# A state-space mixer with a feed-forward layer: products with the prior chunks taken through kept C·B tables, one pair later

## The chip, the cores and the metric

The kernel runs on the eight cores of one Trainium2 chip. Each core computes 128 of the 1,024 output rows and reads all weights; the cores exchange nothing. The metric is the device time of the slowest core, in microseconds (us). Below, DVE is VectorE, ACT ScalarE, POOL GpSimd, PE TensorE, PEld its weight loads, and SP the engine that issues the DMAs.

## The reference

The input is `x` of 2 x 512 x 512. A Mamba-2 mixer, a layer norm over `x + mixer(x)`, a feed-forward layer and a second layer norm follow each other. What matters here is the mixer, with 128 heads of 64 channels, 8 groups with their own B and C (128 wide), and chunks of 128 tokens:

```
proj = x @ in_proj_w.T                     # gate, hBC (hs, B, C), dt
hBC  = silu(causal_conv4(hBC) + conv_b)
xch  = hs * dt;  A_cum = cumsum(dt * A) in each chunk
Y_diag = (C . B) * L @ xch                 # inside a chunk, L = exp(segsum(A_dt))
states = B^T (decay * xch)                 # one per chunk
Y_off  = C . (decayed sum of the earlier chunks' states) * exp(A_cum)
y = Y_diag + Y_off + hs * D;  g = y * silu(gate)
out = rmsnorm per group(g) * norm_w @ out_proj_w.T
```

The feed-forward weights are `base + mean|w - base| * sign(w - base)`, so that a mean over each of three weight matrices is taken first.

## The kernel before

A core owns one chunk and sees 512 columns of tokens: three prior chunks (zeros where there are none) and, last, its own. Every fp32 product with a weight is made of three fp32r products (`mm3`, lines 61 to 65): each weight tile is split into a high part by ScalarE (`split_hi`, line 309) and a low part by GpSimd (`split_lo`, line 745).

**Units.** The mixer's main loop runs over 72 units `m`: eight of B and C (one a group), then 64 pairs of heads, `j = m - 8`. Eight pairs are a group, four pairs a quad. For a pair, TensorE projects the 128 channels of 512 tokens (`project`, line 813), ScalarE applies the first tap (`tap3`, 320), VectorE three more (`conv_taps`, 493), ScalarE silu in place (`silu`, 326), TensorE transposes the four chunks (`to_tokens`, 846), VectorE scales them by dt and decay and makes the skip part (`by_token`, 528), and TensorE makes the products of the pair (`pair`, 876): three that sum the prior chunks' `b_tok^T x` into the state of the pair, and two with the scores of the own chunk, one a head.

**Prior chunks.** In the first eight units the three prior chunks of B are transposed and kept as `b_tok` (`b_copy`, 339), and C·B of the own chunk goes masked into `cb` (`cb_masked`, 505). After a quad, ScalarE copies the states out of PSUM (`state_copy`, 356), TensorE multiplies them with C (`from_state`, 896), and VectorE scales the result (`add_off`, 549); beside it `add_skip` (542) adds the own chunk's part. GpSimd adds both and multiplies with the gate (`gated`, 755), TensorE transposes (`transpose_gated`, 902), ScalarE and VectorE split the result (`gT_split_hi`, 372, `gT_split_lo`, 558), and `project_out` (909) multiplies it with the output weights, eight pairs after their own.

**Scores.** For the next group the cumulated decays of 16 heads are broadcast by a 1 MB DMA (`load_cum`, 246). VectorE subtracts in two halves (`diffs`, 511), ScalarE applies relu and exp to all 16 heads (`exp_scores`, 344), VectorE multiplies with C·B in two halves (`weigh_scores`, 520). Exp needs another table of ScalarE than silu, so each group has two table loads.

**Beside it.** In 48 of the steps VectorE takes the difference of a pair of feed-forward weights (`f_difference`, 584), and ScalarE one step later its absolute sum and sign (`distance`, 381).

**Order.** Each engine's program is written out in the order of the units, with semaphores between engines; there is no planner. ScalarE's step is lines 438 to 473, VectorE's 651 to 694, GpSimd's 790 to 802, TensorE's 929 to 957. TensorE projects unit `m + 1` in step `m`, ScalarE splits the weights of `m + 2`. All loads are issued by SP in one queue (283 to 305), each ahead of its use by as many steps as there are buffers; a wait there holds back all that follows.

## Time and profile before

| | |
|---|---|
| median of three runs | 587.88 us (585.81 to 602.03) |
| the profiled execution | 587.66 us, span of its slowest core 585.9 us |
| spans of the eight cores | 579.0 to 585.9 us |
| PE busy, PEld busy | 494.0 us (84%), 401.2 us (68%) |
| DVE busy | 449.3 us (77%) |
| ACT busy | 394.6 us (67%) |
| POOL busy | 352.2 us (60%) |
| DMA | 98.9 MB, 169 GB/s on average |
| DMAs, size and median landing | weight tile 512 KB, 5.5 us; score rows 1,024 KB, 6.1 us; output weights 256 KB, 4.6 us; first feed-forward loads 448 KB |
| mean granted TensorE clock, core 0 | 0.937 |

The first pair's products begin 82 us into the span and the last pair's end at 491 us; the feed-forward layer begins at 518. A row of a timeline gives the start in us from the span's start, the time in us that the merged instructions took, the engine and line, and in brackets how long the engine had been idle and which instruction released it. Ends of matmuls are modelled, so starts say more than durations there. The granted clock is the share of TensorE's full clock (1.00 is 2.4 GHz, 0.50 is 1.2 GHz). The rows follow after the change.

### The profile page before, as it was taken

The page shows a single profiled execution, that of the slowest core. Times are in us where ns is not written, and L with a number is a line of the kernel's source. Part 1 is how long each engine was busy: PE and PEld are TensorE (multiplying, and loading weights), DVE is VectorE, ACT ScalarE, POOL GpSimd, SP SyncE. Part 2 cuts the span into 40 slices and gives each one's busy share as a digit, 9 for nine tenths or more (in the row PEclk, how much of TensorE's full clock was granted, in tenths as well). Part 3 has the DMA queues.
Part 4 walks back from the last instruction along what each step waited for, and adds up shares of the span by engine and source line. Part 5 has one row for each costly group of instructions (what it writes and reads, how often), then busy time and mean ns, then how long its engine had stood idle before and what let it go on. Part 6 is the DMA issues. An engine that isn't in the chain of part 4 may idle for free. (4 is left out here: it accounts for less than half of the span.)

```text
span 585.9 us, 7652 instructions; the slowest of 8 cores (579.0 to 585.9 us)
## 1 busy us (share of the span) xinstructions
PE 494.0 (84%) x2551; PEld 401.2 (68%) x2551; DVE 449.3 (77%) x688; ACT 394.6 (67%) x686; POOL 352.2 (60%) x216
## 2 busy tenths in 40 slices
PE   2859698989998999899899989989998997357626
PEld 1648577768786878688687868768786886245524
DVE  2398659977968797798769788876977577699994
ACT  3836855596778768786966887696879644434441
POOL 1434254639774765778487658738774865457661
PEclk9988989999998999999899999998999999759758
DMA  8327443556646665675576557665652515534510
GB/s 213 116 75 249 144 141 100 199 192 190 194 164 224 193 205 177 213 246 172 194 198 205 206 180 215 200 239 166 201 197 75 167 55 153 171 125 134 181 63 18
DMA packets 35926, 98.91 MB, mean 169 GB/s; under 512 B 3760, under 2 KB 10288, under 8 KB 34864
## 3 DMA queue, kind: packets, MB, share of 16 engines
q1 hardware_dynamic: 35888, 98.43, 52.7%
q8 instruction: 21, 0.34, 0.2%
q14 instruction: 17, 0.14, 0.1%
HBM read 98.08 MB, written 0.33 MB: 168 GB/s over the span
## 5 line engine op out<-in xcount | busy, mean ns | idle before, releaser
L747 POOL TENSOR_TENSOR w_lo<-w_raw,w_hi 128x1024 fp32r<-128x1024 f32 x72 | 176.8, 2455 | 143.5 <-ACT w_hi L315 143.5
L490 DVE SCALAR_TENSOR_TENSOR conv<-bank,par,conv 128x511 f32<-128x511 f32 (+2 forms) x192 | 143.1, 745 | 14.2 <-ACT conv L323 9.7
L63 PE MATMUL bank<-x_hi,w_hi 128*128 128x512 f32 (+1 forms) x324 | 131.0, 404 | 11.9 <-DVE x_lo L594 10.6
L65 PE MATMUL bank<-x_hi,w_lo 128*128 128x512 f32 (+1 forms) x324 | 125.2, 386 | 0.0
L64 PE MATMUL bank<-x_lo,w_hi 128*128 128x512 f32 (+1 forms) x324 | 124.3, 384 | 0.0
L752 POOL TENSOR_TENSOR wo_lo<-wo_raw,wo_hi 128x512 fp32r<-128x512 f32 x62 | 84.3, 1366 | 51.0 <-ACT wo_hi L354 51.0
L531 DVE TENSOR_TENSOR x_tok<-bank,w_tab 128x512 f32<-128x512 f32 x64 | 44.1, 689 | 79.6 <-PE bank L857 79.5
L323 ACT ACTIVATE conv<-bank,par 128x512 f32<-128x512 f32 x64 | 49.8, 778 | 63.2 <-PE bank L65 63.2
L63 PEld LDWEIGHTS bank<-x_hi,w_hi 128*128 128x128 f32 x324 | 62.3, 192 | 23.3 <-issue 6.9
L328 ACT ACTIVATE conv<-conv 128x512 f32<-128x512 f32 x72 | 45.2, 628 | 48.4 <-DVE conv L490 48.3
L315 ACT ACTIVATE w_hi<-w_raw 128x1024 fp32r<-128x1024 f32 x72 | 75.5, 1049 | 3.2 <-PE bank L65 2.5
L65 PEld LDWEIGHTS bank<-x_hi,w_lo 128*128 128x128 f32 x324 | 61.8, 191 | 12.9
L857 PE MATMUL bank<-ident,conv 128*128 128x128 f32 x280 | 44.2, 280 | 30.5 <-ACT conv L328 23.8
L64 PEld LDWEIGHTS bank<-x_lo,w_hi 128*128 128x128 f32 x324 | 62.2, 192 | 10.2
L888 PEld LDWEIGHTS bank<-x_tok,b_tok 128*128 128x128 f32 x384 | 52.2, 194 | 18.4 <-DVE x_tok L531 14.4
L857 PEld LDWEIGHTS bank<-ident,conv 128*128 128x128 f32 x280 | 34.2, 143 | 41.6 <-ACT conv L328 34.2
L586 DVE TENSOR_TENSOR f_raw<-f_raw 128x448 f32<-128x448 f32 x48 | 60.7, 1265 | 0.0
L888 PE MATMUL bank<-x_tok,b_tok 128*128 128x128 f32 x384 | 55.9, 282 | 5.2 <-DVE x_tok L531 4.1
L1051 POOL TENSOR_TENSOR w_lo<-f_w,w_hi 128x448 fp32r<-128x448 f32 x24 | 34.0, 1430 | 20.8 <-ACT w_hi L1063 20.8
L63 PE MATMUL bank<-w_hi,x_hi 128*128 128x512 f32 (+1 forms) x88 | 42.3, 481 | 3.5 <-POOL w_lo L1051 2.0
L354 ACT ACTIVATE wo_hi<-wo_raw 128x512 fp32r<-128x512 f32 x64 | 38.8, 624 | 8.2 <-DMA wo_raw<-in_w_out 6.3
L63 PE MATMUL bank<-wo_hi,gT_hi 128*128 128x512 f32 x64 | 35.2, 550 | 8.1 <-DVE gT_lo L561 8.1
(153 smaller groups left out, 906.7 us busy)
## 6 DMA issues: line engine op xcount, KB each, us to landing
w_raw<-in_w_tiles SPq DMA_DIRECT2D x72, 512.0 KB, 5.5
f_raw<-in_w_ffn SPq DMA_DIRECT2D x48, 448.0 KB, 4.6
wo_raw<-in_w_out SPq DMA_DIRECT2D x64, 256.0 KB, 4.6
scores<-cum_rows SPq DMA_DIRECT2D x8, 1024.0 KB, 6.1
x_tok<-in_w_ffn SPq DMA_DIRECT2D x4, 896.0 KB, 4.8
b_tok<-in_w_ffn SPq DMA_DIRECT2D x3, 896.0 KB, 4.8
f_base<-in_w_ffn SPq DMA_DIRECT2D x3, 896.0 KB, 4.8
w_raw<-in_w_ffn SPq DMA_DIRECT2D x3, 448.0 KB, 7.7
```

Source lines behind the costliest of these rows:

```text
L63: nc.tensor.matmul(dst, st_hi, mv_hi, start=first, stop=False)
L64: nc.tensor.matmul(dst, st_hi, mv_lo, start=False, stop=False)
L65: return nc.tensor.matmul(dst, st_lo, mv_hi, start=False, stop=last)
L315: nc.scalar.activation(w_hi[m % SPLIT][:, :], w_raw[m % RAW][:, :], ACT.Copy).then_inc(w_hi_done, 1)
L323: nc.scalar.activation(conv[m % 2][:, :], ps_proj[m % 2][:, :], ACT.Identity, scale=p[:, 3:4], bias=p[:, 4:5]).then_inc(tap3_done, 1)
L328: nc.scalar.activation(conv[m % 2][:, :], conv[m % 2][:, :], ACT.Silu).then_inc(hs_done, 1)
L490: return nc.vector.scalar_tensor_tensor(out=acc, in0=src[:, lo - d:lo - d + n], scalar=par, in1=acc, op0=ALU.mult, op1=ALU.add)
L586: nc.vector.tensor_tensor(f_raw[f % 2][:, 0, :], f_raw[f % 2][:, 0, :], f_raw[f % 2][:, 1, :], ALU.subtract).then_inc(f_diff, 1)
L747: nc.gpsimd.tensor_tensor(w_lo[m % SPLIT][:, :], w_raw[m % RAW][:, :], w_hi[m % SPLIT][:, :].bitcast(F32), ALU.subtract).then_inc(w_lo_don ...
L752: nc.gpsimd.tensor_tensor(wo_lo[j % WO][:, :], wo_raw[j % WO][:, :], wo_hi[j % WO][:, :].bitcast(F32), ALU.subtract).then_inc(wo_lo_done, 1)
L857: last = nc.tensor.transpose(ps_tok[:, c * P:(c + 1) * P], conv[m % 2][:, c * P:(c + 1) * P], ident[:, :])
L888: nc.tensor.matmul(ps_state[:, i * P:(i + 1) * P], b_tok[:, gi, c, :], xt[:, i, c, :], start=c == 0, stop=c == PRIOR - 1)
```

## The change

The states go. `b_tok` becomes `cb_prior`: the first eight units multiply all four chunks of B with the own chunk's C, three results are kept as they are and the fourth masked as before. A pair's three products multiply `cb_prior` with the scaled prior chunks and sum into `ps_off`, which `add_off` reads directly. `state_copy` and `from_state` have no successor. The pair's products are made in the next unit's step, and a step of TensorE is now: projection, gate product, output product, products of the pair before, transposes of the gated quad, transposes of the unit's own pair. The scores' relu is split in two halves, in the fourth and sixth step of a group (steps counted from 1); exp moves from the eighth to the seventh step, its first silu to the eighth; the products with C·B move from the beginning of steps 1 and 5 to the middle of steps 8 and 4. The step without a difference becomes the sixth, and the steps with no and with two output weights become the seventh and eighth. At the end of SP's loop, output load 60 comes after the first feed-forward loads instead of ahead of them. Renamed names and changed counts of semaphores are left out below.

```diff
@@ -51,7 +51,7 @@
 OUT_LAG = 8
-F_STEPS = [j for j in range(1, PAIRS) if j % PPG != PPG - 2][:3 * FU]
+F_STEPS = [j for j in range(1, PAIRS) if j % PPG != 5][:3 * FU]
 WO_LEAD = 2
...
@@ -102,9 +102,9 @@
         sh.x_tok0 = sb("x_tok0", [P, QP, NCH, P])
-        sh.b_tok = sb("b_tok", [P, G, PRIOR, P])
+        sh.cb_prior = sb("cb_prior", [P, G, PRIOR, P])
         sh.ffn_base = [t[:, :, :, :].rearrange("p i c n -> p (i c n)")[:, 0:KD * FN].rearrange("p (u n) -> p u n", u=KD)
-                       for t in (sh.x_tok0, sh.b_tok)]
+                       for t in (sh.x_tok0, sh.cb_prior)]
         sh.ld_base = [ctx.enter_context(nc.semaphore(f"f_ld{i}")) for i in range(3)]
...
@@ -215,10 +214,11 @@
         first = j - OUT_LAG + WO_LEAD
-        pairs = () if j % PPG == PPG - 1 else (first - 1, first) if j % PPG == 0 else (first,)
+        pairs = () if j % PPG == PPG - 2 else (first - 1, first) if j % PPG == PPG - 1 else (first,)
         return [p for p in pairs if 0 <= p]
-    WO_REST = wo_units(PAIRS - 2)[-1] + 1
+    WO_REST = wo_units(PAIRS - 1)[-1] + 1
+    WO_ASKED = wo_units(PAIRS - 3)[-1] + WO + 1
...
@@ -297,7 +297,7 @@
                          .rearrange("u p n -> p u n")).then_inc(ld_early[i], 16)
-        for j in range(WO_REST + WO, PAIRS):
+        for j in range(WO_ASKED, PAIRS):
             load_wo(j)
...
@@ -336,15 +336,18 @@
-        def b_copy(gi):
+        def cb_copy(gi):
             act.wait_ge(pe_cb, gi + 1)
-            nc.scalar.activation(b_tok[:, gi, :, :], ps_tok[:, 0:OWN].rearrange("p (c n) -> p c n", c=PRIOR),
-                                 ACT.Copy).then_inc(b_tok_done, 1)
+            nc.scalar.activation(cb_prior[:, gi, :, :], ps_tok[:, 0:OWN].rearrange("p (c n) -> p c n", c=PRIOR),
+                                 ACT.Copy).then_inc(cb_prior_done, 1)
+
+        def relu_scores(gi, half):
+            act.wait_ge(diff_done, 2 * gi + half + 1)
+            rows = scores[gi % 2][:, half * HALF:(half + 1) * HALF, :]
+            nc.scalar.activation(rows, rows, ACT.Relu, scale=-1.0).then_inc(relu_done, 1)
         def exp_scores(gi):
-            act.wait_ge(diff_done, 2 * (gi + 1))
-            nc.scalar.activation(scores[gi % 2][:, :, :], scores[gi % 2][:, :, :], ACT.Relu, scale=-1.0).then_inc(relu_done, 1)
-            act.wait_ge(relu_done, gi + 1)
+            act.wait_ge(relu_done, 2 * (gi + 1))
             nc.scalar.activation(scores[gi % 2][:, :, :], scores[gi % 2][:, :, :], ACT.Exp, scale=-1.0).then_inc(exp_done, 1)
...
@@ -352,12 +355,6 @@
             nc.scalar.activation(wo_hi[j % WO][:, :], wo_raw[j % WO][:, :], ACT.Copy).then_inc(wo_hi_done, 1)
-
-        def state_copy(q):
-            act.wait_ge(pe_pair, QP * (q + 1))
-            if q >= 1:
-                act.wait_ge(pe_off, q)
-            nc.scalar.activation(state[:, :], ps_state[:, :], ACT.Copy).then_inc(state_done, 1)
...
@@ -425,6 +422,8 @@
             nc.scalar.activation(ecum_t[:, :], cum_t[:, :], ACT.Exp).then_inc(ecum_done, 1)
+            relu_scores(0, 0)
+            relu_scores(0, 1)
             exp_scores(0)
...
@@ -438,7 +437,9 @@
-            silu_first = m == G - 1 or (j > 0 and j % PPG == 0)
+            silu_first = m == G - 1 or (j >= 0 and j % PPG == PPG - 1)
+            if j >= QP and j % QP == 3:
+                gT_split_hi(j // QP - 1)
             if silu_first:
...
@@ -447,10 +448,6 @@
                 c_silu(m)
-            if j >= QP and j % QP == 0:
-                state_copy(j // QP - 1)
-            if j >= QP and j % QP == QP - 1:
-                gT_split_hi(j // QP - 1)
             if m == G:
...
@@ -458,23 +455,24 @@
             if m < G:
-                b_copy(m)
+                cb_copy(m)
             if m == G - 2:
                 first_exps()
-            if j >= 0 and j % PPG == PPG - 1 and j // PPG + 1 < G:
+            if j >= 0 and j % QP == QP - 2:
+                gate(j // QP)
+            if j >= 0 and j % PPG == PPG - 2 and j // PPG + 1 < G:
                 exp_scores(j // PPG + 1)
             for jo in wo_units(j):
                 wo_split_hi(jo)
+            if 0 <= j < PAIRS - PPG and j % PPG in (3, 5):
+                relu_scores(j // PPG + 1, j % PPG // 5)
             if j >= QP and j % QP == 2:
                 square(j // QP - 1)
             if j >= 1 and f_unit(j - 1) is not None:
                 distance(f_unit(j - 1))
-            if j >= 0 and j % QP == QP - 2:
-                gate(j // QP)
         for j in range(WO_REST, PAIRS - QP):
             wo_split_hi(j)
-        state_copy(QUADS - 1)
         for j in range(PAIRS - QP, WO_DVE):
...
@@ -547,11 +545,11 @@
         def add_off(q):
-            dve.wait_ge(pe_off, q + 1)
+            dve.wait_ge(pe_pair, QP * (q + 1))
             if q >= 1:
                 dve.wait_ge(y_done, q)
             nc.vector.tensor_tensor(y_off[:, :].rearrange("p (h d) -> p h d", h=HPQ),
-                                    ps_misc[:, :].rearrange("p (h d) -> p h d", h=HPQ),
+                                    ps_off[:, :].rearrange("p (h d) -> p h d", h=HPQ),
                                     ecum_t[:, q * HPQ:(q + 1) * HPQ].unsqueeze(2).to_broadcast([P, HPQ, HD]),
...
@@ -659,12 +657,14 @@
             if j >= QP and j % QP == 0:
+                dve.wait_ge(ecum_done, 1)
                 add_skip(j // QP - 1)
+                add_off(j // QP - 1)
+            if j >= OUT_LAG + PPG - 1 and (j - OUT_LAG) % PPG == PPG - 1:
+                out_add((j - OUT_LAG) // PPG)
             if m == G:
                 scale_table()
             if j >= 0:
-                if j % PPG in (0, PPG // 2):
-                    weigh_scores(j // PPG, j % PPG // (PPG // 2))
                 if j == 0:
...
@@ -675,19 +675,16 @@
                 cb_masked(m)
-            if j >= QP and j % QP == 0:
-                dve.wait_ge(ecum_done, 1)
-                add_off(j // QP - 1)
             if j >= QP and j % QP == 3:
                 gT_split_lo(j // QP - 1)
-            if 0 <= j < PAIRS - PPG and j % PPG in (2, PPG - 2):
-                diffs(j // PPG + 1, j % PPG // (PPG - 2))
+            if j >= -1 and j % PPG in (3, PPG - 1) and j < PAIRS - 1:
+                weigh_scores((j + 1) // PPG, (j + 1) % PPG // (PPG // 2))
+            if 0 <= j < PAIRS - PPG and j % PPG in (2, 4):
+                diffs(j // PPG + 1, j % PPG // 4)
             if j >= 0 and f_unit(j) is not None:
                 f_difference(f_unit(j))
             if j >= PPG and j % PPG == 3:
                 mean_square(j // PPG - 1)
-            if j >= OUT_LAG + PPG - 1 and (j - OUT_LAG) % PPG == PPG - 1:
-                out_add((j - OUT_LAG) // PPG)
             if j == F_STEPS[-1] + 2:
...
@@ -845,21 +842,27 @@
             pe.wait_ge(hs_done, m + 1)
-            if 1 <= m <= G:
-                pe.wait_ge(b_tok_done, m)
-                pe.wait_ge(cb_done, m)
-            elif m > G:
+            if m == G:
+                pe.wait_ge(cb_prior_done, G)
+                pe.wait_ge(cb_done, G)
+                pe.wait_ge(const_done, 1)
+            else:
                 pe.wait_ge(x_tok_done, m - G)
                 pe.wait_ge(skip_done, m - G)
-            if m == 0:
-                pe.wait_ge(const_done, 1)
-            for c in range(PRIOR if m < G else NCH):
+            for c in range(NCH):
                 last = nc.tensor.transpose(ps_tok[:, c * P:(c + 1) * P], conv[m % 2][:, c * P:(c + 1) * P], ident[:, :])
             last.then_inc(pe_tok, 1)
         def c_dot_b(gi):
+            pe.wait_ge(hs_done, gi + 1)
             pe.wait_ge(c_done, gi + 1)
-            nc.tensor.matmul(ps_tok[:, OWN:S], conv[gi % 2][:, OWN:S], cT[:, gi, :], start=True, stop=True).then_inc(pe_cb, 1)
+            if gi >= 1:
+                pe.wait_ge(cb_prior_done, gi)
+                pe.wait_ge(cb_done, gi)
+            for c in range(NCH):
+                last = nc.tensor.matmul(ps_tok[:, c * P:(c + 1) * P], conv[gi % 2][:, c * P:(c + 1) * P], cT[:, gi, :],
+                                        start=True, stop=True)
+            last.then_inc(pe_cb, 1)
...
@@ -870,38 +873,33 @@
                 rows = wT if c < PRIOR else dtT
-                last = nc.tensor.transpose(ps_state[:, c * P:(c + 1) * P], rows[:, c * P:(c + 1) * P], ident[:, :])
+                last = nc.tensor.transpose(ps_off[:, c * P:(c + 1) * P], rows[:, c * P:(c + 1) * P], ident[:, :])
             last.then_inc(pe_tab, 1)
...
             q, i, gi = j // QP, j % QP, j // PPG
             pe.wait_ge(x_tok_done, j + 1)
-            pe.wait_ge(sc_done, 2 * gi + 1 + j % PPG // (PPG // 2))
             if i == 0 and q >= 1:
-                pe.wait_ge(state_done, q)
+                pe.wait_ge(off_read, q)
                 pe.wait_ge(diag_read, q)
...
             xt = x_tok[q % 2]
             for c in range(PRIOR):
-                nc.tensor.matmul(ps_state[:, i * P:(i + 1) * P], b_tok[:, gi, c, :], xt[:, i, c, :],
+                nc.tensor.matmul(ps_off[:, i * P:(i + 1) * P], cb_prior[:, gi, c, :], xt[:, i, c, :],
                                  start=c == 0, stop=c == PRIOR - 1)
+            pe.wait_ge(sc_done, 2 * gi + 1 + j % PPG // (PPG // 2))
             for h in range(2):
...
             last.then_inc(pe_pair, 1)
-        def from_state(q):
-            pe.wait_ge(state_done, q + 1)
+        def transpose_gated(q):
+            pe.wait_ge(g_done, q + 1)
             if q >= 1:
                 pe.wait_ge(gT_lo_done, q)
-            nc.tensor.matmul(ps_misc[:, :], cT[:, q * QP // PPG, :], state[:, :], start=True, stop=True).then_inc(pe_off, 1)
-
-        def transpose_gated(q):
-            pe.wait_ge(g_done, q + 1)
-            pe.wait_ge(off_read, q + 1)
             for i in range(QP):
...
@@ -938,25 +936,24 @@
                 project_c(m + 1)
-            to_tokens(m)
+            if G <= m + 1 < UNITS:
+                gate_slice(m + 1)
+            if j >= OUT_LAG:
+                project_out(j - OUT_LAG)
+            if j >= 1:
+                pair(j - 1)
+            if j >= QP and j % QP == 2:
+                transpose_gated(j // QP - 1)
             if m < G:
                 c_dot_b(m)
+            else:
+                to_tokens(m)
             if m == 2:
                 cum_tables()
             if m == G - 1:
                 scale_table()
-            if G <= m + 1 < UNITS:
-                gate_slice(m + 1)
-            if j >= QP and j % QP == 0:
-                from_state(j // QP - 1)
-            if j >= QP and j % QP == 2:
-                transpose_gated(j // QP - 1)
-            if j >= OUT_LAG:
-                project_out(j - OUT_LAG)
-            if j >= 0:
-                pair(j)
-
-        from_state(QUADS - 1)
+
+        pair(PAIRS - 1)
         for j in range(PAIRS - OUT_LAG, PAIRS - QP):
```

## Rows read from the trace of the kernel before

**Rows 1.** One stretch: us; busy PE, PEld, DVE, ACT, POOL; granted clock, DMA share, GB/s.

```profile
182.88:236.34 53.46, 50.89 (x268) 41.12 (x268) 42.34 (x66) 41.36 (x74) 36.56 (x21) 0.97 0.62 198
```

**Rows 2.** TensorE's timeline: start, us, instruction, idle before; stops ahead of transposes.

```profile
129.87 1.11 PE L857 MATMUL bank<-ident,conv 128*128 128x128 f32 x4 [2.80 <-ACT conv L328]
...
236.34 0.66 PE L857 MATMUL bank<-ident,conv 128*128 128x128 f32 x4 [2.14 <-ACT conv L328]
...
288.31 0.66 PE L857 MATMUL bank<-ident,conv 128*128 128x128 f32 x4 [2.14 <-ACT conv L328]
...
447.45 0.66 PE L857 MATMUL bank<-ident,conv 128*128 128x128 f32 x4 [2.13 <-ACT conv L328]
```

**Rows 3.** TensorE's timeline, same columns: two pairs and a state product.

```profile
240.46 0.48 PE L63 MATMUL bank<-x_hi,w_hi 128*128 128x512 f32 x1
...
243.31 0.60 PE L857 MATMUL bank<-ident,conv 128*128 128x128 f32 x4
...
246.18 0.48 PE L63 MATMUL bank<-x_hi,w_hi 128*128 128x512 f32 x1
...
252.34 0.48 PE L63 MATMUL bank<-x_hi,w_hi 128*128 128x512 f32 x1
...
262.42 1.02 PE L900 MATMUL bank<-state,cT 128*128 128x512 f32 x2
```

**Rows 4.** The page's costliest groups: busy, mean ns; idle before and its releaser.

```profile
L888 PEld LDWEIGHTS bank<-x_tok,b_tok 128*128 128x128 f32 x384 | 52.2, 194 | 18.4 <-DVE x_tok L531 14.4
...
L315 ACT ACTIVATE w_hi<-w_raw 128x1024 fp32r<-128x1024 f32 x72 | 75.5, 1049 | 3.2 <-PE bank L65 2.5
...
L586 DVE TENSOR_TENSOR f_raw<-f_raw 128x448 f32<-128x448 f32 x48 | 60.7, 1265 | 0.0
```

**Rows 5.** ScalarE's timeline: exp and table switch, then one step of a group.

```profile
232.43 1.92 ACT L348 ACTIVATE scores<-scores 128x2048 f32<-128x2048 f32 x1
...
234.37 1.28 ACT L328 ACT_TABLE_LOAD   x1
...
252.07 0.58 ACT L366 ACTIVATE sg<-bank 128x512 f32<-128x512 f32 x1
...
253.50 0.62 ACT L328 ACTIVATE conv<-conv 128x512 f32<-128x512 f32 x1
...
254.02 1.13 ACT L377 ACTIVATE gT_hi<-bank,par 128x128 fp32r<-128x128 f32 x4
...
255.40 0.78 ACT L323 ACTIVATE conv<-bank,par 128x512 f32<-128x512 f32 x1 [0.25 <-PE bank L65]
```

**Rows 6.** VectorE's timeline in the same group.

```profile
253.82 2.83 DVE L586 TENSOR_TENSOR f_raw<-f_raw 128x448 f32<-128x448 f32 x1
...
259.59 1.12 DVE L561 SCALAR_TENSOR_TENSOR gT_lo<-bank,par,gT_hi 128x128 fp32r<-128x128 f32 x4
...
262.56 1.22 DVE L525 TENSOR_TENSOR scores<-scores,cb 128x1024 f32<-128x1024 f32 x1
...
263.69 0.68 DVE L531 TENSOR_TENSOR x_tok<-bank,w_tab 128x512 f32<-128x512 f32 x1
...
266.71 0.68 DVE L553 TENSOR_TENSOR y_off<-bank,ecum_t 128x512 f32<-128x512 f32 x1
```

**Rows 7.** GpSimd's timeline at the long difference of the rows above.

```profile
253.67 2.50 POOL L747 TENSOR_TENSOR w_lo<-w_raw,w_hi 128x1024 fp32r<-128x1024 f32 x1 [1.01 <-ACT w_hi L315]
```

**Rows 8.** TensorE's timeline at the end of the mixer.

```profile
488.76 0.66 PE L857 MATMUL bank<-ident,conv 128*128 128x128 f32 x4 [0.79 <-ACT conv L328]
...
504.61 0.77 PE L63 MATMUL bank<-wo_hi,gT_hi 128*128 128x512 f32 x1 [8.08 <-DVE gT_lo L561]
```

**Rows 9.** ScalarE's timeline at the end of the mixer.

```profile
501.03 0.63 ACT L354 ACTIVATE wo_hi<-wo_raw 128x512 fp32r<-128x512 f32 x1 [6.26 <-DMA wo_raw<-in_w_out]
```

**Rows 10.** The DMA queue's timeline at the end of the mixer.

```profile
491.64 2.80 SPq L244 DMA_DIRECT2D wo_raw<-in_w_out  x3
```

**Rows 11.** The page's DMA issues: count, KB each, median us to landing.

```profile
wo_raw<-in_w_out SPq DMA_DIRECT2D x64, 256.0 KB, 4.6
```

23 lines of the change are left out of this document (11 added, 12 removed).

## The prediction

> **What bounds the kernel now.** I read the span cut into stretches first [rows 1]. In one group of eight pairs TensorE is busy 50.9 of 53.5 us, VectorE and ScalarE 42, GpSimd 37: TensorE is nearest to its limit, but all four are close enough that their order decides. The granted clock is 0.97 there, so some 3.2 us of the stretch ran at 1.2 GHz, the rest at 2.4.
>
> Then the places where TensorE stands still [rows 2]. Once a group, ahead of the transposes of its first pair, it waits 2.1 to 2.8 us for ScalarE's silu. From the first of these stops to the last are six groups: (447.45 - 129.87) / 6 = 52.9 us each. The group from 236.34 to 288.31 took 52.0, the one of [rows 1] 53.5; the low clock follows the stop there, so a stretch of low clock costs about 1.5 us, and by the mean about half of the groups have one.
>
> Between the stops TensorE is dense [rows 3]: a plain pair takes 246.18 - 240.46 = 5.72 us, 2.85 of it the projection; a pair with the transposes of the gated tile 252.34 - 246.18 = 6.16. So a group holds 8 x 5.72 + 2 x 0.44 = 46.6 us of work that the change keeps. The other 6.3 us are the stop (2.1), the two products with the state, 1.0 each [rows 3] (together 2.0), low clock (0.8), and mostly the wait of the pair products for VectorE's scaling, 14.4 us of weight-load idle over the whole stage [rows 4], about 1.2 a group.
>
> **The change, part by part.** I call T the moment when TensorE ends the transposes of a pair, in the new order the end of its step.
>
> *State removed.* Sixteen state products leave TensorE: 2.0 us a group. Sixteen state copies leave ScalarE, which is not on the path there. The three 128-column products a pair stay three, with another stationary tile: nothing.
>
> *Products a pair later, transposes last.* The products wait no longer for VectorE's scaling: it has some 4 us of projection, gate and output product as cover. That takes away the 1.2 a group. In exchange VectorE gets its input only at T. It then scales and runs three taps, 266.71 - 263.69 = 3.0 us [rows 6], ScalarE's silu takes 0.5 to 0.6 [rows 5], and the transposes want this at T + 5.3. So 1.7 us of slack cover it. In the fourth step of a group VectorE also has the gated tile's low parts (1.1), half a score product (1.2) and the difference of the feed-forward weights (1.27 on average, [rows 4]) [rows 6]: 3.0 + 1.1 + 1.2 + 1.3 = 6.6 against 5.7. It enters the fifth about 1 us late, does two additions (0.6 each) first, and ends its taps 5.2 after T: silu is 0.5 us late, a small new stop, and the sixth step begins about 1.4 us late.
>
> *The score passes.* Exp goes to the seventh step, silu-first to the eighth. This is the new long chain, and the next projection's weights hang on it, since their split stands behind that silu on ScalarE and behind it GpSimd's low part. From T of the sixth step: scaling and taps 3.0; silu 0.5; tap3 0.7; gate 0.5; table 1.3; exp 1.9; square 0.6 (taken as the silu, same shape); gated high parts 1.0; table 1.3; silu 0.6: 11.4. Then the split 1.0 [rows 4] and its low part 2.5 [rows 7]: 14.9 us. (Durations: [rows 5].) TensorE has 6.16 + 5.72 = 11.9 us of work for it. In the old order 4.1 us of work lay from the late transposes to the projection (236.34 to 240.46, [rows 2, 3]); that cover is gone, as the transposes come last. So TensorE stops 3.0 us ahead of the projection, 4.4 if VectorE began 1.4 late. A group is then 46.6 + 3.0 + 0.3 = 49.9, or 46.6 + 4.4 + 0.5 = 51.5. I take 50.8, nearer to the late end, because the mean difference is 1.27 us. Longer stops than now should bring the low clock at least as often; five in seven at 1.5 is 1.1: 51.9 against 52.9, 1.0 gained a group.
>
> Every switch of ScalarE's table stands twice in that chain. In the rows the load is 1.28 us, it starts 0.02 after exp ends, and the waiting transposes start 0.07 after load plus silu [rows 2, 5]. The Trainium skill (ScalarE: Activation LUTs, What ACT_TABLE_LOAD costs) counts a drain of about 1.38 us more for every switch, which would put the chain 2.8 us longer and the whole at about 594; the rows leave no room for such a drain, so it gets no chance of its own.
>
> *The queue of loads.* The row broadcast for a group now waits for a product one step later, and blocks the weight loads behind it on SP. It is issued at about T, and a weight load behind it is wanted some 6 us later. Alone they land in 6.1 and 5.5 us (the page's medians), one behind the other in 8 perhaps, 2 late. GpSimd is busy with the gated tile then, so I cost it at nothing; if that cover fails, 1 to 2 us a group.
>
> *Start.* Eight times three transposes become three products: a state product of 512 columns takes 1.0, so one of 128 about 0.25, and four transposes 0.60 with their tail, 0.15 each or less [rows 3]. That is 0.3 to 0.5 a unit, 4 at most in all, nothing where TensorE waits anyway, even a gain of 0.7 where the first gate product moves ahead of a long wait. I take +1.5.
>
> *End.* TensorE stands 8.1 us ahead of the last four output products [rows 8]. ScalarE waited 6.3 us for an output weight [rows 9], whose load was issued at 491.64, behind four loads of feed-forward weights (lines 297 to 299, 1.8 MB), and landed at 501.0 [rows 10], against 4.6 as a rule [rows 11]. In the new schedule the queue's loop ends one output load earlier, so the big loads are asked for some 7 us sooner and are out of the way. Silu of the last pair to output product 60 is 15.9 now [rows 8]; anew: split 56 and its low part 2, load 60 lands 4.6 later, two more splits, square, high parts and low parts, together about 11. I take -5; bounds 0 and -6.5. What comes after hangs on VectorE's order behind these low parts and moves along.
>
> **The sum.** The profiled execution took 587.7 us (span 585.9 and 1.8 around it), 0.2 below the median of 587.88. Start +1.5. First group: state product -1.0, product waits -1.5, longer stop +0.9, so -1.6. Six groups: -6.0. Last group, without exp: -2.0 - 0.5 = -2.5. End -5.0. Together -13.6: **574**.
>
> **Rivals.** *More gained.* VectorE is on time and the clock stays high: 50.2 a group, 2.7 gained; with the shorter first stop the sum is 563. For it: differences go down to 0.6 us without GpSimd. Against: their mean is twice that. Should ScalarE's chain be hidden altogether, 46.6 a group gives 539; this needs 3 us that no row offers.
>
> *Nothing in the groups.* The new stop eats what the state gave: 52.9 a group, so 580; with the end not gained either, 585.
>
> *Slower: difference and distance in lockstep.* In the new order ScalarE's distance pass of a step wants a difference that VectorE makes only 3 to 7 us after T, and the weight split stands behind it. One difference took 2.83 us [rows 6], while GpSimd's split of 2.50 had begun 0.15 earlier [rows 7]. Distance 1.1, split 1.0 and low part 2.5 must be over by the projection two steps on, 11.4 after T, so it decides from the point where a difference ends later than 6.8 after T. If each took 3.1 (split plus its own 0.6), the steps with much on VectorE (third, fourth, fifth, eighth) would be 0.5, 1.6, 2.6 and 2.3 late, 7 a group; half of it beside the stop, seven groups give +25 and with the other gains about 605. Against: the differences now often miss GpSimd's splits, and I see no reason why all should meet them. The Trainium skill (SBUF — State Buffer, Who interferes with whom) says that a VectorE instruction with two SBUF inputs and a GpSimd one that reads SBUF hold the shared pair one at a time and the other fully blocks; the one long row agrees, and by that rule 3.1 us is the most a difference can take behind one split.
>
> *Not what it says.* The matrices are the same product regrouped and no loop changes; I see no way in which the work removed is not removed.
>
> **Chances.** Forecast (568 to 579) 0.45; more gained (557 to 568) 0.20; chain hidden 0.06; nothing in the groups (579 to 590) 0.20; slower 0.09. A measurement of this kernel can tell about 2% from no change, here 576 to 600. Faster: two thirds of the forecast's share and both cases above it, 0.55; slower than 600: 0.07; within: 0.38. The range leaves out half of the hidden chain with a little of the gain, and the slower cases: 556 to 590.
>
> **What would show it.** Right: a group period of 50 to 52.5; one stop a group of 3 to 4.5 us, mostly at the projection's first matmul, released by GpSimd's low part; no wait of pair products on the scaling; a small silu stop in the fifth step; the wait for an output weight at the end gone and the last output products about 11 us after the last silu. Wrong: weight splits late in many steps, released through the distance pass (then slower); or the projection never waiting (then far faster); or the end still waiting for its load.

## The result: slower by 2.7%, and the profile after

The changed kernel took 603.03 us in the median (601.01 to 603.82) against 587.77 for the kernel before in the same comparison: a ratio of 1.027, 95% interval 1.022 to 1.031. The forecast was 574 with a range to 590; the time is 13 us beyond the range, on the other side. (Where a median below and its ratio disagree, the ratio counts, as it leaves out runs in which one half of the chip ran slower; counted runs of e1, e5, e12 and e14 and all of e9 still hold a few such cores, so there the fastest runs or the period of core 3 say more.)

The costliest groups of the page, line, engine, operation, count, then busy time, mean ns, and idle time ahead with its releaser:

```profile
L744 POOL TENSOR_TENSOR w_lo<-w_raw,w_hi 128x1024 fp32r<-128x1024 f32 x72 | 186.1, 2584 | 145.8 <-ACT w_hi L315 145.8
L63 PE MATMUL bank<-x_hi,w_hi 128*128 128x512 f32 (+1 forms) x324 | 137.7, 425 | 40.7 <-POOL w_lo L744 31.7
...
L584 DVE TENSOR_TENSOR f_raw<-f_raw 128x448 f32<-128x448 f32 x48 | 68.6, 1430 | 4.9 <-DMA f_raw<-in_w_ffn 4.9
...
L890 PEld LDWEIGHTS bank<-x_tok,cb_prior 128*128 128x128 f32 x384 | 53.1, 193 | 6.4 <-DVE x_tok L529 1.5
```

and, from the view of VectorE's groups, the products with C·B:

```profile
L523 DVE TENSOR_TENSOR scores<-scores,cb 128x1024 f32<-128x1024 f32 x16 | 29.9, 1871 | 0.0
```

The wait of the pair products' weight loads on the scaling is gone as meant: 1.5 us, from 14.4 [rows 4]. In its place TensorE waits 31.7 us for low parts of weights. VectorE's differences rose from 1265 ns [rows 4] to 1430, and its products with C·B take 1871 ns on the mean; all sixteen took 1.21 to 1.23 us before, as the one in [rows 6].

The same budget for both kernels, over six groups from the first long stop of a group to the seventh, is the main reading of this case. It is taken on each kernel's slowest core (core 0 before, core 5 after). First the view by stretches of the kernel before (start and end, length, then busy time and count of PE, PEld, DVE, ACT and POOL, granted clock, DMA share, GB/s), and its waits of TensorE (engine, line, what it waited for, total us, times, longest):

```profile
129.87:447.45 317.58, 301.97 (x1608) 245.84 (x1608) 254.20 (x396) 248.21 (x439) 219.50 (x126) 0.98 0.61 197
```
```profile
PE bank L857 <- ACT conv L328: 13.5, 6, 2.8
PE bank L888 <- DVE x_tok L531: 1.8, 6, 0.3
```

and the kernel after (its waits are those behind the first stop, up to and with the last):

```profile
129.29:460.60 331.31, 294.58 (x1585) 248.60 (x1585) 271.28 (x397) 241.67 (x433) 227.54 (x127) 0.96 0.59 192
```
```profile
PE bank L63 <- POOL w_lo L744: 26.6, 19, 2.6
PE bank L63 <- DVE gT_lo L559: 5.6, 6, 1.0
PE bank L853 <- ACT conv L328: 4.6, 6, 0.8
```

TensorE's busy time fell by 7.4 us, 1.2 a group: the state products really left, and some low clock came in their place. Its idle time, the length less the busy time, rose from 15.6 to 36.7, from 2.6 to 6.1 a group. So a group takes 55.2 us instead of 52.9. (The last four of the six take 54.83 each; the first two take 56.0, with the granted clock at 0.95 to 0.96 instead of 0.97.) Where the waits stand is seen in TensorE's timeline of one group (start, us, instruction, idle ahead):

```profile
316.19 0.50 PE L63 MATMUL bank<-x_hi,w_hi 128*128 128x512 f32 x1 [0.89 <-POOL w_lo L744]
...
326.52 0.47 PE L63 MATMUL bank<-wo_hi,gT_hi 128*128 128x512 f32 x1 [0.94 <-DVE gT_lo L559]
```
```profile
334.90 0.66 PE L853 MATMUL bank<-ident,conv 128*128 128x128 f32 x4 [0.77 <-ACT conv L328]
...
342.40 0.50 PE L63 MATMUL bank<-x_hi,w_hi 128*128 128x512 f32 x1 [0.78 <-POOL w_lo L744]
...
350.94 0.50 PE L63 MATMUL bank<-x_hi,w_hi 128*128 128x512 f32 x1 [2.62 <-POOL w_lo L744]
```

Counting TensorE's steps from 1, these are the projection that begins step 4, the output product of step 5, the transposes of step 6 (for the silu behind VectorE's fifth step), the projection of step 8 and, longest, that of step 1 of the next group: the handover behind exp. Only the last and the small silu stop were forecast.

By the starts of ScalarE's first taps (of unit 0, pair 0, pair 9, pair 57 and pair 63), the whole difference of the two spans (600.7 - 585.9 = 14.8) divides so: ahead of unit 0 -2.2, the eight units of B and C +3.0, first group +2.2, six groups +13.5, the last six pairs +1.3, the end -3.0.

### The profile page after: what moved, and what is told of

It is laid out like the page before. It is cut to its first block and busy times, and to the rows that moved or that the text cites. A ratio compares the mean times of both kernels' runs of the same rounds, so it can differ in the third digit from the quotient of the medians.

```text
span 600.7 us, 7556 instructions; the slowest of 8 cores (594.6 to 600.7 us)
## 1 busy us (share of the span) xinstructions
PE 488.9 (81%) x2543; PEld 411.7 (69%) x2543; DVE 470.1 (78%) x688; ACT 385.8 (64%) x678; POOL 362.5 (60%) x216
## 5 line engine op out<-in xcount | busy, mean ns | idle before, releaser
L744 POOL TENSOR_TENSOR w_lo<-w_raw,w_hi 128x1024 fp32r<-128x1024 f32 x72 | 186.1, 2584 | 145.8 <-ACT w_hi L315 145.8
L63 PE MATMUL bank<-x_hi,w_hi 128*128 128x512 f32 (+1 forms) x324 | 137.7, 425 | 40.7 <-POOL w_lo L744 31.7
L488 DVE SCALAR_TENSOR_TENSOR conv<-bank,par,conv 128x511 f32<-128x511 f32 (+2 forms) x192 | 143.2, 746 | 11.4 <-ACT conv L323 6.9
L65 PE MATMUL bank<-x_hi,w_lo 128*128 128x512 f32 (+1 forms) x324 | 130.6, 403 | 0.0
L64 PE MATMUL bank<-x_lo,w_hi 128*128 128x512 f32 (+1 forms) x324 | 130.5, 403 | 0.0
L584 DVE TENSOR_TENSOR f_raw<-f_raw 128x448 f32<-128x448 f32 x48 | 68.6, 1430 | 4.9 <-DMA f_raw<-in_w_ffn 4.9
L890 PEld LDWEIGHTS bank<-x_tok,cb_prior 128*128 128x128 f32 x384 | 53.1, 193 | 6.4 <-DVE x_tok L529 1.5
L890 PE MATMUL bank<-x_tok,cb_prior 128*128 128x128 f32 x384 | 54.0, 277 | 0.8 <-DVE x_tok L529 0.8
L853 PE MATMUL bank<-ident,conv 128*128 128x128 f32 x256 | 39.6, 277 | 10.4 <-ACT conv L328 10.4
L381 ACT ACTIVATE f_raw<-f_raw 128x448 f32<-128x448 f32 x48 | 27.4, 572 | 24.7 <-DVE f_raw L584 24.6
L63 PE MATMUL bank<-w_hi,x_hi 128*128 128x512 f32 (+1 forms) x88 | 36.9, 419 | 3.1 <-DVE x_lo L1110 1.4
```

What stands on the lines that cost most here:

```text
L63: nc.tensor.matmul(dst, st_hi, mv_hi, start=first, stop=False)
L64: nc.tensor.matmul(dst, st_hi, mv_lo, start=False, stop=False)
L65: return nc.tensor.matmul(dst, st_lo, mv_hi, start=False, stop=last)
L488: return nc.vector.scalar_tensor_tensor(out=acc, in0=src[:, lo - d:lo - d + n], scalar=par, in1=acc, op0=ALU.mult, op1=ALU.add)
L584: nc.vector.tensor_tensor(f_raw[f % 2][:, 0, :], f_raw[f % 2][:, 0, :], f_raw[f % 2][:, 1, :], ALU.subtract).then_inc(f_diff, 1)
L744: nc.gpsimd.tensor_tensor(w_lo[m % SPLIT][:, :], w_raw[m % RAW][:, :], w_hi[m % SPLIT][:, :].bitcast(F32), ALU.subtract).then_inc(w_lo_don ...
```

## The experiments

Each ran against the kernel before on the same chip. "Period" is a group's, from ScalarE's first taps of core 3, pair 9 to pair 57 (52.9 before, 54.65 after); waits and busy time of TensorE are over the same stretch and a group, and waits with no releaser that the trace shows, "issue", count among them. Code is cut, with cuts marked by dots. The edits of e1, e2, e6, e10, e11 and e13 are shown against the kernel before, the others against the kernel after.

### One part of the change at a time

**e1: only the kept products.** Order and passes of before; relu is in two halves back to back, and `add_off` stands beside `add_skip`, ahead of the scaling.

```diff
-                nc.tensor.matmul(ps_state[:, i * P:(i + 1) * P], b_tok[:, gi, c, :], xt[:, i, c, :],
+                nc.tensor.matmul(ps_off[:, i * P:(i + 1) * P], cb_prior[:, gi, c, :], xt[:, i, c, :],
...
-            if j >= QP and j % QP == 0:
-                from_state(j // QP - 1)
```

> The states are gone as in the changed kernel, but TensorE's step is in the old order (projection, transposes, gate product, gated transposes, output product, products of the same pair) and the score passes are where they were. Theory A, the loss comes from the order of TensorE's step (transposes last): only the gain of the state products is left, 2.0 us a group, so a group period of about 50.9 instead of 52.9 and 570 to 575 us. Theory B, the loss comes from the moved score passes: the same here, 570 to 575. Theory C, the kept C.B products themselves cost more than the states they replace: 588 or more.

Measured: 610.96 us (604.5 and 605.1 in the two fastest), ratio 1.036 (1.030 to 1.041), period 55.3. The pair products waited 2.6 us for the scaling in the fifth step, 3.0 a group with smaller ones, where 0.3 stood before; the silu stop stayed 2.2. Part of it is my own edit: `add_off` ahead of the scaling costs VectorE 0.7 there. But the gain of 2.0 did not come. By its time this is the case in which the kept products cost more than the states, but the products themselves did not get longer: 277 ns on the mean in the kernel after, 282 before. I read it so that the products with the state had been time in which VectorE scaled. That is an argument and not shown, as the other placement of `add_off` was not tried.

**e2: only the order.** Products a pair later, transposes last; kept products; passes of before.

```diff
+            if G <= m + 1 < UNITS:
+                gate_slice(m + 1)
+            if j >= OUT_LAG:
+                project_out(j - OUT_LAG)
+            if j >= 1:
+                pair(j - 1)
+            if j >= QP and j % QP == 2:
+                transpose_gated(j // QP - 1)
```

> States gone, products a pair later and transposes last as in the changed kernel, but relu, exp and the products with C.B in their old steps. Theory A (order): the loss is here, 595 to 610 us, a group period of 54 us or more. Theory B (score passes): about the time of the kept-tables-only kernel, 570 to 575.

Measured: 623.24 us, ratio 1.065 (1.062 to 1.068), slower than either theory had it; period 57.7, waits 8.1 a group: 3.65 for low parts of weights, 1.75 silu, 1.1 issue, 0.9 low parts of the gated tile, 0.6 scaling.

**e3: only the passes.** Kept products, TensorE's order of before, exp and score passes of after; `add_off` stands as in e1. The addition of the outputs (`out_add`) stayed at the end of VectorE's step, now behind a C·B product and a difference (`LAST` is False here).

```diff
-            if j >= OUT_LAG + PPG - 1 and (j - OUT_LAG) % PPG == PPG - 1:
+            if LAST and j >= OUT_LAG + PPG - 1 and (j - OUT_LAG) % PPG == PPG - 1:
                 out_add((j - OUT_LAG) // PPG)
...
+            if not LAST and j >= OUT_LAG + PPG - 1 and (j - OUT_LAG) % PPG == PPG - 1:
+                out_add((j - OUT_LAG) // PPG)
```

> States gone, score passes parted and moved as in the changed kernel, but TensorE's step in the old order with the pair's products in its own step. Theory A (order): no loss, 560 to 575 us, since relu leaves the chain of the table switch and the work behind the transposes covers the weight split. Theory B (score passes): the loss is here, 590 us or more.

Measured: 660.91 us, ratio 1.128 (1.126 to 1.130). Output products waited up to 4.1 us for that addition, pair products up to 4.2 for the scaling. It shows how dear a badly placed pass is, not what the parts of this change are worth. The parts do not add up: e1, e2 and e3 are each slower than the whole, e1 by 0.65 us a group, the others by more. So these three do not say whether the order or the passes cost the time.

### The handover

**e4: weight split ahead of silu in the eighth step.** In effect, as the file writes it with a switch:

```diff
-            silu_first = m == G - 1 or (j >= 0 and j % PPG == PPG - 1)
+            silu_first = m == G - 1
```

> The changed kernel, but in the eighth step of a group ScalarE splits the next weights ahead of the silu, as in the other steps. The trace shows a stop of 2.6 us a group before a projection, released by GpSimd's low part. If that stop is silu, split and low part in a row (3.6 us) behind the table switch, it shrinks by 1.5 to 2 us a group: about 590 us and a period of 53. If something else holds the low part, nothing changes: 600 to 605.

Measured: 593.29 us, ratio 1.014 (1.010 to 1.017), period 53.6, near the 590 and 53 expected; half of the loss or more hangs on this one line (7.5 us by the ratios, 9.7 by the medians). ScalarE's timeline of after shows the chain, GpSimd's low part behind it:

```profile
340.72 1.28 ACT L351 ACT_TABLE_LOAD   x1
342.01 1.92 ACT L351 ACTIVATE scores<-scores 128x2048 f32<-128x2048 f32 x1
343.83 0.61 ACT L367 ACTIVATE junk<-g 128x512 f32<-128x512 f32 x1
344.35 0.19 ACT L367 ACTIVATION_READ_ACCUMULATOR junk<-g 128x1 f32 x1
344.44 1.12 ACT L374 ACTIVATE gT_hi<-bank,par 128x128 fp32r<-128x128 f32 x4
345.58 1.28 ACT L328 ACT_TABLE_LOAD   x1
346.88 0.63 ACT L328 ACTIVATE conv<-conv 128x512 f32<-128x512 f32 x1
347.42 1.04 ACT L315 ACTIVATE w_hi<-w_raw 128x1024 fp32r<-128x1024 f32 x1
```
```profile
348.53 2.36 POOL L744 TENSOR_TENSOR w_lo<-w_raw,w_hi 128x1024 fp32r<-128x1024 f32 x1 [6.18 <-ACT w_hi L315]
```

Split and low part wait for a table load and a silu, 1.8 us, for which TensorE has no work left. Yet e4's waits are 5.8 us a group (0.6 of them put down to issue), nearly as before the edit: they are now at most 1.2 long. What fell most is the busy time, 48.5 to 47.8, by the clock. After the long stop of the kernel after, its stretches read (the column behind the counts in brackets is the granted clock):

```profile
341.02:350.94 9.92, 6.51 (x38) 5.28 (x36) 6.84 (x12) 9.88 (x17) 3.74 (x3) 1.00 0.26 93
350.94:353.00 2.06, 2.06 (x6) 1.66 (x7) 2.06 (x6) 1.72 (x3) 2.06 (x2) 0.69 0.34 38
353.00:355.00 2.00, 2.00 (x6) 1.58 (x5) 2.00 (x2) 0.00 (x0) 2.00 (x2) 0.50 0.90 346
355.00:362.00 7.00, 7.00 (x39) 5.95 (x39) 6.04 (x8) 3.39 (x6) 5.50 (x3) 0.99 0.36 112
```

At 0.50, 1.2 GHz, for some 3.3 us, in every group of this core; in e4 the granted clock is 1.00 over all six. By an estimate, half of the 3.3, a stop of 2.6 cost 1.7 on top; on core 3, where one group of the six had no low clock, 0.8 a group of it is seen in the busy time.

### VectorE and GpSimd

**e5 and e6: no differences.** After and before without the 48 differences of feed-forward weights on VectorE; ScalarE's pass takes the raw weights in their place, so that the result is not the reference's.

```diff
-            act.wait_ge(f_diff, f + 1)
+            act.wait_ge(ld_f[f % 2], 16 * (f // 2 + 1))
...
-            if j >= 0 and f_unit(j) is not None:
-                f_difference(f_unit(j))
```

> The changed kernel without VectorE's 48 differences of feed-forward weights; ScalarE takes sums and signs of the raw weights at the same places, so the binarised weights are not the reference's. Theory C: VectorE, busy 20.8 us longer than before because its products with C.B (1.87 us each instead of 1.22) and differences (1.43 instead of 1.27) meet GpSimd's splits, makes the small stops of a group (gated low parts 0.94, silu 0.77, and through them some of the low-part stops): they go, the period falls from 54.8 to 52 or 53, 583 to 591 us. Theory A, order alone (silu, split and low part in a row without cover): the stop of 2.6 and the low-part stops stay, 597 us or more.

> Control: the kernel before without the 48 differences (same part left out). Its groups stop only for the silu behind exp, which VectorE does not set; the waits of pair products for the scaling shrink. 583 to 587 us under either theory; theory C wants the difference to the run above to be under 5 us, theory A over 10.

Measured: e5 593.07 us, ratio 1.010 (1.005 to 1.016), period 53.05; e6 581.08, 0.988 (0.985 to 0.992), period 51.6. Without any difference the new kernel is still 12 us slower than the old (10 by the fastest runs), 1.45 a group against 1.73 with them. So the rival in which they decide is refuted: they are worth 3 to 5 of the 15 us. The C·B products took 1590 ns in e5: they still met the splits.

**e7 and e8: gated tile ahead of the output weight's low part on GpSimd, with e4's edit; e8 also issues the row broadcast one step later.**

```diff
+            if j >= QP and j % QP == 1:
+                gated(j // QP - 1)
             for jo in wo_units(j):
                 wo_split_lo(jo)
-            if j >= QP and j % QP == 1:
-                gated(j // QP - 1)
```

> The changed kernel with the weight split ahead of the silu in the eighth step, and on GpSimd the gated tile's sum and product ahead of the output weight's low part instead of behind it. The trace of the changed kernel shows GpSimd idle 2.6 us for the output weight's high part, then sum and product (2.6 us), then the low part of the weights for which TensorE stops 0.8 to 1.1 us twice a group. If that order makes those two stops they go: 1.7 us a group less than with the split alone, 580 to 584 us. If the late load (next run) or the late split holds them: 590 to 594.

> As the run above, and the broadcast of the score rows is asked for one step later, behind one more weight load. ScalarE waited 1.2 us a group for a weight load that stood behind that broadcast. If this adds to the stop before the third or fourth projection: 0.5 to 1 us a group less than the run above, 575 to 580. If the load is hidden: the same as above.

Measured: e7 600.31 us, ratio 1.023 (1.021 to 1.025); e8 599.77, 1.023 (1.018 to 1.028). e7 missed, 7 us worse than e4. The gated tile came earlier, but its addition now met VectorE's difference, which took 1.72 instead of 0.62; taps, silu and exp came later, and the silu stop at the handover became 2.4. Against e4 the waits for low parts of weights did fall, from 2.0 to 0.7 a group, but those for silu rose from 2.3 to 4.3. e8 equals e7 within the noise of 0.5%: the place of the broadcast in the load queue costs nothing there.

**e9: second half of the C·B product from VectorE's fourth step to its second, with e4's edit.**

```diff
-            if j >= -1 and j % PPG in (3, PPG - 1) and j < PAIRS - 1:
-                weigh_scores((j + 1) // PPG, (j + 1) % PPG // (PPG // 2))
+            if j >= -1 and j % PPG in (1, PPG - 1) and j < PAIRS - 1:
+                weigh_scores((j + 1) // PPG, (1, 0)[j % PPG // (PPG - 1)])
```

> The kernel after, with the weight split ahead of silu in the eighth step (as in the run before, 593.3 us, period 53.6) and the second half of the C.B product moved from the fourth step of VectorE to the second, whose end is followed by 2.4 us of idle time. Theory (VectorE is late in steps three to five, because C.B product and differences meet GpSimd's splits there): VectorE reaches the fifth step some 1.5 us earlier, the silu stop of 0.6 in the fifth step and part of the 0.8 at the sixth projection go, 0.7 to 1.0 a group, together about 587 to 588. Rival (the stops come from the chain of weight splits and move elsewhere): 592 to 594.

Measured: 601.46 us, ratio 1.026 (1.024 to 1.028); by core 3 the period is 54.2 against 53.6 in e4, 0.6 a group slower where 0.7 to 1.0 were to be gained: missed. That product took 1.22 in its new place, but VectorE was later by it, and the subtraction of the third step now ran into a split: 3.15 us. A moved pass moves whom the next ones meet.

**e12 and e14: no difference in the fourth, or in the third, step of the first five groups, with e4's edit** (the five are made in the last groups).

```diff
-F_STEPS = [j for j in range(1, PAIRS) if j % PPG != 5][:3 * FU]
+F_STEPS = [j for j in range(1, PAIRS) if j % PPG != 5 and (j % PPG != 3 or j > 5 * PPG)][:3 * FU]
```

> The kernel after with the weight split ahead of silu in the eighth step (593.3 us, period 53.6), and in the first five groups no difference of feed-forward weights in the fourth step; the five differences are made in the last three groups instead, so all 48 are there. Theory (VectorE's overfull fourth step makes the wait for the gated tile's low parts and the late silu of the fifth step): the stops of 0.9 and 0.65 at steps four and five shrink to about 0.3 together, 1.2 in each of four and a half groups, the last groups cost up to 1: 588 to 589. Rival (the rings through VectorE and GpSimd only trade places, as in the two runs before): 592 to 600.

> As the run with no difference in the fourth step of the first five groups, but it is the third step that has none (weight split ahead of silu in the eighth step, all 48 differences made, five of them late). Read by the period of its second to fifth group. Theory: the difference of 2.82 us behind a split of 3.41 in the third step is what makes the low parts of the gated tile late, so the stop of 0.9 ahead of the output product goes, and the low part stretched with it gets 1 us shorter: period 52.0 to 52.6 against 53.6 (and 53.1 without the difference of the fourth step). Rival (only trading places): 53.1 to 54.5 with the stop of 0.9 still there or another in its place. The end is some 3 to 5 us later, as there.

Measured: e12 599.37 us, ratio 1.020 (1.015 to 1.024), but 594.8 and 595.1 in the two fastest, against 592.8 to 593.4 in e4. The period of the middle groups is 53.0 against 53.6; the whole gained nothing, since the last differences made TensorE wait 3.3 for their sum at the end of the mixer. The silu stop of the fifth step went (0.6 a group), the wait for the gated tile's low parts did not move. e14 ran only twice, and its time, 601.05, is too uncertain to be used. Its period is 53.2, with the same wait, although VectorE had been idle ahead of it. Its timeline, and the output product of TensorE that waits:

```profile
314.31 0.69 DVE L529 TENSOR_TENSOR x_tok<-bank,w_tab 128x512 f32<-128x512 f32 x1 [2.82 <-PE bank L853]
314.92 0.28 DVE L535 TENSOR_TENSOR skip<-bank,d_b 128x128 f32<-128x128 f32 x1
315.12 2.31 DVE L488 SCALAR_TENSOR_TENSOR conv<-bank,par,conv 128x511 f32<-128x511 f32 x3
317.34 1.12 DVE L559 SCALAR_TENSOR_TENSOR gT_lo<-bank,par,gT_hi 128x128 fp32r<-128x128 f32 x4
```
```profile
318.61 0.47 PE L63 MATMUL bank<-wo_hi,gT_hi 128*128 128x512 f32 x1 [0.90 <-DVE gT_lo L559]
```

That refuted my reading that the stretched difference of the third step made them late. Input at 314.3, scaling and taps until 317.3, low parts until 318.5: 4.2 after T (as the prediction calls the end of the step's transposes), while projection and gate product keep TensorE only until 317.7, 3.4 after T. The 0.9 is built into the order.

**e15: low parts of the gated tile ahead of the scaling, with e4's edit.**

```diff
+            if j >= QP and j % QP == 3:
+                gT_split_lo(j // QP - 1)
             if j >= 0:
...
-            if j >= QP and j % QP == 3:
-                gT_split_lo(j // QP - 1)
```

> The kernel after with the weight split ahead of silu in the eighth step (period 53.6) and VectorE's low parts of the gated tile ahead of the scaling in their step, not behind the taps. Theory: the stop of 0.9 ahead of the output product of the fifth step is built into the order. VectorE has its input at T, scales and runs taps for 3.0 and the low parts for 1.1, so they are ready 4.1 after T, and the output product wants them 3.45 after T, behind projection and gate product. With the low parts first that stop is gone; silu of that step is 1.1 later, within the slack of 1.7 where VectorE is on time. Period 52.7 to 53.0, about 589. Rival (scaling later by 1.1 gives it back as a late silu of the fourth or fifth step): 53.4 to 54.2, 592 to 597.

Measured: 588.81 us, ratio 1.002 (0.999 to 1.005), period 52.7, as expected. The view of TensorE's waits over six groups:

```profile
PE bank L853 <- ACT conv L328: 14.3, 12, 1.8
PE bank L63 <- POOL w_lo L744: 14.0, 15, 1.3
```

No wait for low parts of the gated tile is left. The silu stop of one step rose from 0.66 to 1.76, but others fell. Two edits of order give back the whole loss, and no more: 4.7 us of waits a group remain, against 2.4 in the kernel before (core 3).

### The old order

**e10: kernel before with relu parted**, subtractions in steps 3 and 6, relu halves in steps 4 and 7. **e11: also the end of the load queue as after.**

```diff
-            nc.scalar.activation(scores[gi % 2][:, :, :], scores[gi % 2][:, :, :], ACT.Relu, scale=-1.0).then_inc(relu_done, 1)
...
+            if 0 <= j < PAIRS - PPG and j % PPG in (3, 6):
+                relu_scores(j // PPG + 1, j % PPG // 6)
```

```diff
-        for j in range(WO_REST + WO, PAIRS):
+        for j in range(WO_REST + WO - 1, PAIRS):
```

> The kernel before with its states, its order and its C.B products; only the relu of the scores is made in two halves ahead of the chain of exp (second subtraction in the sixth step instead of the seventh, relu halves in steps four and seven of ScalarE). Theory: in the old order the relu of 1.9 us stands in the chain that ends in the stop of 2.1 us a group, so that stop goes down to 0.3 and seven groups give 12.6: about 574. Rival (the order's remaining chains stand close behind, as in the kernel after): the stop goes, others of 1 to 1.5 appear, 581 to 586.

> The run before it (relu in parts, old order, states) and the end of the load queue as in the kernel after: output load 60 is asked for after the first feed-forward loads, not ahead of them. Theory: the wait of 6.3 us for that output weight is gone, and 4.5 us less than the run before it, about 569.5. Rival (the end is set by the feed-forward loads and what follows gives it back): the same as the run before it within 1 us.

Measured: e10 590.35 us, ratio 0.999 (0.997 to 1.000); e11 591.12, ratio 0.992 (0.989 to 0.995). e10 missed: the stop fell from 2.13 to 0.82 a group, but the wait for the scaling rose from 0.3 to 1.77. VectorE shows why, at the fourth and fifth step:

```profile
259.77 1.95 DVE L593 TENSOR_TENSOR f_raw<-f_raw 128x448 f32<-128x448 f32 x1
...
262.54 1.84 DVE L532 TENSOR_TENSOR scores<-scores,cb 128x1024 f32<-128x1024 f32 x1
```

The same difference took 1.11 and the same product 1.22 in the kernel before [rows 6]. The difference begins 0.93 behind the start of a split of 2.4 there, 1.77 behind it in the kernel before, and in both it ends 0.5 behind the split; the product meets the low part that follows. e11 against e10 is 0.7%, 4.0 us: the end of the queue alone gives most of what the prediction took (-5).

**e13: e11 without a difference in the fourth step of the first five groups**, as in e12.

> The old order with states, relu in two parts and the shorter end (ratio 0.992 to the kernel before), and no difference in the fourth step of the first five groups. There a difference of 1.95 and a C.B product of 1.84, both stretched, made VectorE's scaling late, and the pair products of the sixth step waited 1.76 us. Theory: that stop goes in five groups, 1.5 each, 7 us less: about 575, ratio 0.980. Rival (it only trades places): 580 to 584.

Measured: 579.48 us, ratio 0.977 (0.974 to 0.979), as expected: faster than both kernels. 51.1 a group in the middle; waits of four groups:

```profile
PE bank L864 <- ACT conv L328: 3.3, 4, 0.8
PE bank L895 <- DVE x_tok L538: 2.4, 4, 0.6
```

1.4 us a group. Here the edit that gave 0.6 in the new order gave 1.7; I read it so that both stretched instructions stood in TensorE's way and nothing else did.

## Why the prediction was wrong, by its own steps

*State removed: right.* 2.0 forecast, busy time down 1.2 with more low clock in it; in e4, at a granted clock of 1.00, it is 47.8 against 50.3 before.

*Products a pair later, "that takes away the 1.2 a group": wrong by 0.9.* I read the idle time of the weight loads, 14.4 us [rows 4]. TensorE's matmuls waited only 4.1 for the same scaling, and 1.8 in six groups, 0.3 each (the table above): weight loads run ahead, and their waiting is mostly under a matmul. The line of the page of before that I should have read:

```profile
L888 PE MATMUL bank<-x_tok,b_tok 128*128 128x128 f32 x384 | 55.9, 282 | 5.2 <-DVE x_tok L531 4.1
```

The 0.9 was work, so the kept work of a group was 47.5 (busy 50.3, less 2.0 of state and 0.8 of low clock), not 46.6.

*The new chain, 3.0 to 4.4 ahead of the projection: right in kind, too high.* It is one stop of 2.6 at the place named. *Silu of the fifth step, 0.3 to 0.5: 0.75.* *Low clock, 1.1: 1.6,* by the busy time of 49.1 less those 47.5.

*The step that failed most is the sum of stops, in what it left out.* It follows two chains, silu and the handover. Two more projections wait 0.9 and 0.8 for low parts (1.8 a group with smaller ones) and the output product of step 5 waits 0.9. This last one hardly needed a new number: scaling and taps 3.0, low parts 1.1 and the projection's 2.85 stood in the text, and a gate product adds some 0.6 to 0.7. But I compared VectorE's total with the length of the step (6.6 against 5.7), and not each result with the place where it is wanted. Waits taken for 4.2 a group were 6.1, 1.9 more. With the 0.9 above and 0.5 more low clock this is 3.3, and by that the group is away from the forecast (+2.3 instead of -1.0).

Why the other projections wait is shown only in part. Both wait for the low part that stands behind a gated tile on GpSimd, in steps 3 and 7. For the one of step 3, GpSimd and then ScalarE's split for it:

```profile
309.52 1.30 POOL L749 TENSOR_TENSOR wo_lo<-wo_raw,wo_hi 128x512 fp32r<-128x512 f32 x1 [2.56 <-ACT wo_hi L357]
...
313.40 2.74 POOL L744 TENSOR_TENSOR w_lo<-w_raw,w_hi 128x1024 fp32r<-128x1024 f32 x1
```
```profile
311.64 1.06 ACT L315 ACTIVATE w_hi<-w_raw 128x1024 fp32r<-128x1024 f32 x1 [1.17 <-DMA w_raw<-in_w_tiles]
```

GpSimd idles 2.56 for an output weight's high part, which stands on ScalarE behind a silu that waited 3.15 for taps. Then come that weight's low part, the gated tile, and only then, at 313.40, the low part that TensorE takes at 316.19. e7 changed this order, and those waits fell to a third. So late taps are where it begins: ScalarE waited 21 us in the six groups for differences (never there before) and 40 instead of 22 for taps. e5 puts the differences at 0.3 of the 1.7 a group; that the rest lies in VectorE's order, which begins only at T, is my reading. How much of it is the stretched C·B product was not separated.

*The slower rival (differences and distance in lockstep, 605):* its time was near by luck. Its mechanism carries 3 to 5 of the 15 us by e5 and e6, so it was not the cause. I looked on the slow side for one large wait, and several small ones came.

*First group -1.6: +2.2; last -2.5: +1.3.* The same stops stand there; no run took them apart. *Start +1.5: +3.0.* The view by stretches, from the taps of unit 0 to those of the first pair, first before and then after:

```profile
23.34:75.07 51.73, 37.56 (x215) 32.25 (x213) 39.20 (x72) 35.40 (x59) 16.75 (x8) 0.90 0.45 143
```
```profile
21.16:75.91 54.75, 40.56 (x236) 35.65 (x234) 40.22 (x72) 35.89 (x61) 17.16 (x8) 0.87 0.45 135
```

TensorE is busy 3.0 longer and idle 14.2 in both: none of it went into the waits, where I had put half. A unit's transposes and product before, then its four products after, at full clock:

```profile
50.25 0.52 PE L857 MATMUL bank<-ident,conv 128*128 128x128 f32 x3
50.61 0.39 PE L862 MATMUL bank<-cT,conv 128*128 128x128 f32 x2
```
```profile
49.84 1.10 PE L863 MATMUL bank<-cT,conv 128*128 128x128 f32 x8
```

They end 0.75 and 1.10 behind their start: 0.35 a unit, 2.8 in eight, as costed (0.3 to 0.5).

*End -5: -3.0 by the spans,* from the last pair's taps; e11 gives the load queue alone -4.0. ScalarE's wait for an output weight, 6.3 us [rows 9], is 1.17 now, and the transposes behind the last silu and output product 60 stand on TensorE at

```profile
515.96 0.63 ACT L357 ACTIVATE wo_hi<-wo_raw 128x512 fp32r<-128x512 f32 x1 [1.17 <-DMA wo_raw<-in_w_out]
```
```profile
508.53 0.97 PE L853 MATMUL bank<-ident,conv 128*128 128x128 f32 x4 [1.75 <-ACT conv L328]
...
519.88 0.47 PE L63 MATMUL bank<-wo_hi,gT_hi 128*128 128x512 f32 x1 [2.55 <-DVE gT_lo L559]
```

From the one to the other it is 11.4; 11 was forecast, and it was 15.9 before [rows 8].

*Load queue costed at nothing: right, and for the reason given.* The load did come late in the kernel after: the split at 311.64 waited 1.17 for it. But it ended at 312.70, and GpSimd was busy with the gated tile until 313.40, so 0.7 of that cover was left. *Tables:* exp at 342.01 starts 0.01 after its load ends (340.72, 1.28), silu at 346.88 starts 0.02 after its own (345.58, 1.28). The Trainium skill (ScalarE: Activation LUTs, What ACT_TABLE_LOAD costs) counts a drain of about 1.38 us beside the load for every switch; these rows show none.

## What to carry to other kernels

Before work is taken from the busiest engine, ask what waits behind it: here 2 us of products a group, and an order that left VectorE time for its passes, went together, and 3.5 us of waits came in their place. For each result that another engine wants, compare its time with the moment of use; a total against the length of a step hides it. Read idle time on the matmuls, not on the weight loads, and put passes that touch the same memory where they don't meet.
